# Attention and routed feed-forward: projection and routing of batch 0 placed between the heads of batch 1

**Profiler page.** The page is one execution under the profiler, slowest core; times in us unless marked ns, Lnnn a source line. Parts: engine busy times, 40 slices in busy tenths (PEclk is TensorE's granted clock), DMA queues, the critical chain, the costliest instruction groups (busy, mean ns, idle before and its releaser), DMA issues.

```text
span 950.1 us, 30730 instructions
## 1 busy us (share of the span) xinstructions
PE 802.4 (84%) x11729; PEld 551.3 (58%) x11729; DVE 682.6 (72%) x1184; ACT 535.1 (56%) x1007; POOL 609.1 (64%) x589
## 2 busy tenths in 40 slices
PE   1179997269999999999999999999999996099960
PEld 1179996125555555555555555555555786099960
DVE  6845467578788888888878888888887677345552
ACT  2366464146666666666666666666666543066730
POOL 3870244518888888888888888888888411750714
PEclk9999898579999999999999999999999997589985
DMA  9643121000000000000000000000000000142222
GB/s 255 181 148 99 40 67 51 20 0 3 3 2 0 0 0 0 0 0 1 2 3 3 3 1 0 0 0 0 0 0 2 2 2 2 63 141 79 75 68 57
DMA packets 50957, 32.59 MB, mean 34 GB/s; under 512 B 5448, under 2 KB 48624, under 8 KB 50880
## 3 DMA queue, kind: packets, MB, share of 16 engines
q1 hardware_dynamic: 46784, 23.10, 8.9%
q0 software_dynamic: 4096, 8.40, 2.9%
HBM read 17.00 MB, written 14.42 MB: 33 GB/s over the span
## 4 chain that ended last, share of the span: by engine, by line
PE 80%; POOL 7%; DVE 6%; issue 3%; DMA 2%; ACT 2%; POOLq 0%; ACTq 0%; SPq 0%; DVEq 0%
PE bank L1053 12%; PE bank L1052 12%; PE bank L1065 8%; PE duo L1040 7%; PE bank L1067 7%; PE bank L1069 7%; POOL sorted_in L472 4%; POOL heads L485 3%; PE bank L832 3%; PE bank L740 2%; PE bank L739 2%; PE bank L741 2%; PE duo L1018 2%; PE duo L1019 1%; PE bank L1115 1%
## 5 line engine op out<-in xcount | busy, mean ns | idle before, releaser
L1456 DVE TENSOR_REDUCE tilemax<-duo 128x1 f16<-128x1024 f32 x256 | 301.5, 1221 | 54.8 <-PE duo L1040 53.9
L526 POOL TENSOR_TENSOR work<-work 128x512 f16<-128x512 f32 x190 | 213.5, 1137 | 41.4 <-ACT work L704 41.4
L704 ACT ACTIVATE work<-bank 128x512 f32<-128x512 f32 x256 | 152.8, 597 | 94.4 <-PE bank L1053 94.4
L1053 PE MATMUL bank<-work,keys_h 128*128 128x512 f16 x512 | 194.2, 379 | 0.0
L1052 PE MATMUL bank<-work,uk 128*128 128x512 f16 x512 | 193.9, 379 | 0.0
L526 POOL TENSOR_TENSOR plow<-xl 128x512 f16<-128x512 f32 x126 | 142.4, 1152 | 45.0 <-ACT xl L704 45.0
L485 POOL DMA_INDIRECT heads<-sorted_out,slot x64 | 64.8, 1013 | 130.1 <-DMA sorted_out<-work 111.8
L1065 PEld LDWEIGHTS bank<-work 128*128 128x128 bf16 x1024 | 95.7, 97 | 44.5 <-issue 21.3
L1065 PE MATMUL bank<-work 128*128 128x65 f16 x1024 | 120.7, 193 | 0.0
L1067 PE MATMUL bank<-work 128*128 128x64 f16 x1024 | 120.7, 195 | 0.0
L1069 PE MATMUL bank<-work 128*128 128x65 f16 x1024 | 119.4, 191 | 0.0
(11 more groups left out here) (229 smaller groups left out, 2374.4 us busy)
## 6 DMA issues: line engine op xcount, KB each, us to landing
heads<-sorted_in SPq DMA_DIRECT2D x44, 128.0 KB, 2.5
sorted_out<-work SPq DMA_DIRECT2D x44, 128.0 KB, 1.9
heads<-ffn_w SPq DMA_DIRECT2D x8, 512.0 KB, 7.3
sorted_in<-work SPq DMA_DIRECT2D x24, 128.0 KB, 2.1
x<-attn_z SPq DMA_DIRECT2D x4, 256.0 KB, 4.4
sorted_in<-heads,slot POOLq DMA_INDIRECT x64, 2.2
heads<-sorted_out,slot POOLq DMA_INDIRECT x64, 2.5
work<-maxrows SPq DMA_DIRECT2D x64, 1.0 KB
```

The lines of the kernel that those rows point to most:

```text
L526: pool.tensor_tensor(plow[s % RING], prob[s % RING], hi, ALU.subtract).then_inc(plow_pool, 1)
L704: act.activation(prob[s % RING], bank[2 + s % 2][:, :], ACT.Exp, scale=SCALE).then_inc(exp_done, 1)
L1053: pe.matmul(bank[2 + s % 2][:, :], keys_h[:, k], q2[i][:, t], start=False, stop=True).then_inc(st_done, 1)
L1456: dve.tensor_reduce(tilemax[c][:, n:n + 1], extra(c, n + n // 2), AX.X, ALU.max).then_inc(smax_red, 1)
```

**Starting point.**

| | before |
|---|---|
| median of 3 runs | 950.32 us (949.52 to 951.66) |
| profiled execution, its own time | 951.85 us |
| its span | 950.1 us |
| TensorE matmul busy | 802.4 us (84%) |
| VectorE busy | 682.6 us (72%) |
| GpSimd busy | 609.1 us (64%) |
| ScalarE busy | 535.1 us (56%) |

**Computes.**

```python
def ffn(x):                                   # E = 8 experts, F = 512, TOP_K = 2
    logits = xf @ gate_w
    top_w, top_idx = jax.lax.top_k(logits, 2)
    top_w = softmax(top_w)
    combine = zeros((t, 8)).at[arange(t)[:, None], top_idx].add(top_w)
    h = gelu(einsum('td,edf->tef', xf, w1) + b1, approximate=False)
    y = einsum('tef,efd->ted', h, w2) + b2
    return einsum('ted,te->td', y, combine)

def attention(x):                             # q, k, v each through two products
    scores = einsum('bihd,bjhd->bhij', q, k) / sqrt(64)
    out = einsum('bhij,bjhd->bihd', softmax(scores), v)
    return out.reshape(b, n, 1024) @ fco_w + fco_b

x = x + 0.5 * ffn(layernorm(x))
x = x + attention(layernorm(x))
x = x + 0.5 * ffn(layernorm(x))
```

**Patch.** The projection of the eight tiles of batch 0 runs between heads 16 and 17, while all engines leave the attention for it. The rest of batch 0's way to its blocks is put into heads 24 to 31, one piece at the first step of a head: the root in head 24, the norm (on GpSimd) in 25, the turns in 26 and 27, logits and the first choice in 28, the second choice in 29, the weights' exponential in 30, counts and slots in 31. These heads are written out one by one where a loop held them; `xh` and `xl` serve the attention as buffers, so two tiles `early_xh` and `early_xl` hold the normalised batch 0. The sixteen transfers of half 2 stand behind GpSimd's last head, as in the kernel before, but their slots are known by then. Behind the last head only batch 1's eight tiles are projected; the turn of its second group, its logits, choice and slots become asides within the blocks of half 2.

```diff
+        ROOTS_IN, NORMS_IN, TURNS_IN, LOGITS_IN, ROUTER_IN, GAP_IN, COUNT_IN = 24, 25, (26, 27), 28, (28, 29), 30, 31
+        ALONE = 24
...
-        def run_heads(eng, head):
+        def run_heads(eng, head, between):
...
+            head(H, 0, (0, 1, 1, 1))
+            between()
+            head(H + 1, 1, (1, 1, 1, 1))
+            with eng.Fori(H // 2 + 1, ALONE // 2) as p:
+                head(2 * p, 0, (1, 1, 1, 1))
+                head(2 * p + 1, 1, (1, 1, 1, 1))
+            for h in range(ALONE, NH):
+                head(h, h % 2, (1, 1, 1, 1), last=h == NH - 1)
...
             def head(h, i, b, last=False):
                 for s in range(STEPS):
+                    if s == 0 and isinstance(h, int) and h == NORMS_IN:
+                        for g in range(2):
+                            ln_norm(2, g)
...
-            run_heads(pool, head)
-
-            for g in range(2):
-                ln_norm(2, g)
+            run_heads(pool, head, lambda: None)
+
             scatter(2)
             scatter(3)
...
+            run_heads(act, head, lambda: project_batch(0))
+            act.wait_ge(wcol_ready, 6)
+            project_batch(1)
+            ln_root(2, 2)
             ln_root(2, TG - 1)
-            gap_exp(2)
-            ln_high(2, TG - 2)
-            ln_high(2, TG - 1)
+            ln_high(2, 2)
+            blocks(2, aside=((1, lambda: ln_high(2, TG - 1)),))
+            blocks(3)
             gap_exp(3)
-            blocks(2)
-            blocks(3)
...
                     scores(h, i, b[1], s)
+                    if s == 0 and isinstance(h, int):
+                        if h in TURNS_IN + (LOGITS_IN, COUNT_IN):
+                            pe.wait_ge(head_ready, HALVES * h - 1)
+                        if h in TURNS_IN:
+                            turn_ln(2, TURNS_IN.index(h))
+                        if h == LOGITS_IN:
+                            logits(2)
+                        if h == COUNT_IN:
+                            count(2)
...
+            def early_project():
+
+                u_ = HALVES * (H + 1) - 1
+                pe.wait_ge(head_ready, HALVES * H)
+                pe.wait_ge(exp_done, STEPS * (H + 1))
+                pe.wait_ge(smax_red, TPG * (u_ + 3))
+                pe.wait_ge(q_lo, u_ + 4)
+                pe.wait_ge(maxrows_ready, u_ + 2)
+                project_batch(0)
+                pe.wait_ge(o_added, JB)
+
+            run_heads(pe, head, early_project)
+            for t in range(STEPS - LAG, STEPS):
+                values(NH - 1, BATCH - 1, t)
+            pe.wait_ge(head_ready, UNITS)
+            project_batch(1)
+            pe.wait_ge(o_added, NT)
+            turn_ln(2, 2)
+            blocks(2, aside=((1, lambda: turn_ln(2, TG - 1)), (4, lambda: logits(3)), (8, lambda: count(3))))
             blocks(3)
...
+                    if s == 0 and isinstance(h, int):
+                        if h == NORMS_IN:
+                            for g in range(2):
+                                ln_rstd(2, g)
+                        if h in TURNS_IN:
+                            ln_low(2, TURNS_IN.index(h))
+                        if h in ROUTER_IN:
+                            router(2, (ROUTER_IN.index(h),))
+                        if h == COUNT_IN:
+                            slots(2)
+                            weights(2)
...
+            def project_batch(b):
+
+                first = b * JB
+                if b == 0:
+                    dve.wait_ge(xbias_added, 1)
+                for n in range(first, first + JB, 2):
+                    turned_low(n, 0)
+                    if n > first:
+                        add_out(n - 1, 1)
+                        out_stats(n - 2)
+                    turned_low(n + 1, 1)
+                    add_out(n, 0)
+                    if n > first:
+                        out_stats(n - 1)
+                    if n - first == TPG:
+                        out_variance(b * 2)
+                        if b == 1:
+                            ln_norm(2, 2)
+                add_out(first + JB - 1, 1)
+                out_stats(first + JB - 2)
+                out_stats(first + JB - 1)
+                out_variance(b * 2 + 1)
+
+            run_heads(dve, head, lambda: project_batch(0))
+            normalise(UNITS - 1, NH - 1, 1)
+            project_batch(1)
+            ln_norm(2, TG - 1)
+            ln_low(2, 2)
+            blocks(2, aside=((1, lambda: ln_low(2, TG - 1)), (5, lambda: router(3, (0,))), (7, lambda: router(3, (1,))),
+                             (9, lambda: slots(3))))
+            blocks(3)
             weights(3)
-            blocks(2)
-            blocks(3)
```

More of the change, by code:

```diff
@@ L147, in macaron_block, with router_views @@
         zeros = view(7232, 512)
[L148 to L153, removed]
+        def router_views(at):
+            three = [view(at + i * NT * E, NT * E).rearrange("p (n e) -> p n e", e=E) for i in range(3)]
+            sel = view(at + 384, PICKS * NT * E).rearrange("p (r n e) -> p r n e", r=PICKS, e=E)
+            placed = view(at + 640, PICKS * PT * E).rearrange("p (r n e) -> p r n e", r=PICKS, e=E)
+            grid = [view(at + 768 + i * E * E, E * E).rearrange("p (a e) -> p a e", e=E) for i in range(3)]
+            slot32 = view(at + 960, PICKS * PT).rearrange("p (r n) -> p r n", r=PICKS)
+            passed = view(at + 1024, NB * (E - 1)).rearrange("p (b e) -> p b e", e=E - 1)
+            return *three, sel, placed, *grid, slot32, passed
+        ROUTER_AT = [512, 512, 3104, 512]
         g32 = [view(2048 + 512 * i, 512) for i in range(2)]
@@ L187, in macaron_block @@
         maxrows = [sb(f"maxrows{i}", [TPG, P], F16) for i in range(2)]
-        oh = [view(1024 * i, 512, F16) for i in range(2)]
-        ol = [view(1024 * i + 512, 512, F16) for i in range(2)]
+        oh = [view(3104 + 1024 * i, 512, F16) for i in range(2)]
+        ol = [view(3104 + 1024 * i + 512, 512, F16) for i in range(2)]
         x_in = [sem(f"x_in{i}") for i in range(TG)]
@@ L254, in ln_bank, with xh_of, xl_of @@
         def ln_bank(n, g):
+            if n == 2:
+                return bank[0] if g < 2 else bank[7]
             return bank[6 + g % 2]
+        def xh_of(n, g):
+            return early_xh[:, g * TGW:(g + 1) * TGW] if n == 2 and g < 2 else xh[:, g * TGW:(g + 1) * TGW]
+        def xl_of(n, g):
+            return early_xl[:, g * TGW:(g + 1) * TGW] if n == 2 and g < 2 else xl[:, g * TGW:(g + 1) * TGW]
         def eight_heads(m, n):
@@ L274, in logit_bank, with count_bank, turned_bank, out_bank @@
         def logit_bank(i):
-            return bank[5] if i < PARTS else bank[0]
+            return bank[(5, 5, 0, 7)[i]]
+        def count_bank(i):
+            return bank[(4, 4, 0, 7)[i]]
+        def turned_bank(i, c):
+            return bank[2 + 2 * i + c]
+        def out_bank(i):
+            return bank[6 + i][:, 0:D]
         def u_bank(i):
@@ L284, in extra @@
             return duo[(c + k) % 2]
-        def run_heads(eng, head):
+        def run_heads(eng, head, between):
             head(0, 0, (0, 0, 0, 0))
             head(1, 1, (0, 0, 0, 0))
[L290 to L298, removed]
+            with eng.Fori(1, H // 2 - 1) as p:
+                head(2 * p, 0, (0, 0, 0, 0))
+                head(2 * p + 1, 1, (0, 0, 0, 0))
+            head(H - 2, 0, (0, 0, 0, 1))
+            head(H - 1, 1, (0, 0, 1, 1))
+            head(H, 0, (0, 1, 1, 1))
[6 more added lines that the diff above has]
+                head(h, h % 2, (1, 1, 1, 1), last=h == NH - 1)
         def upto(most, n):
@@ L411, in _ @@
                     for g in range(NG):
-                        if part == 0 and g == 3:
+                        if part == 0 and g == (3, 9)[k]:
                             load_blocks(PARTS * k + 1)
@@ L462, in ln_norm, with scatter_tile @@
                 last.then_inc(xn_pool, 1)
+            def scatter_tile(i, t, r):
+                part = i % PARTS
+                pool.indirect_dma_start(
+                    out=sorted_in[part], out_offset=bass.IndirectOffsetOnAxis(ap=slot[:, i, r, t:t + 1], axis=0),
+                    in_=xnorm(i // PARTS * 2, part * PT + t), in_offset=None).then_inc(scattered[i], 16)
             def scatter(i):
@@ L471, in scatter @@
                     for r in range(PICKS):
-                        pool.indirect_dma_start(
-                            out=sorted_in[part], out_offset=bass.IndirectOffsetOnAxis(ap=slot[:, i, r, t:t + 1], axis=0),
-                            in_=xnorm(i // PARTS * 2, part * PT + t), in_offset=None).then_inc(scattered[i], 16)
+                        scatter_tile(i, t, r)
             def gather(i):
@@ L704, in head @@
                     act.activation(prob[s % RING], bank[2 + s % 2][:, :], ACT.Exp, scale=SCALE).then_inc(exp_done, 1)
+                    if s == 0 and isinstance(h, int):
+                        if h == ROOTS_IN:
+                            for g in range(2):
```

(102 more changed lines are left out.)

41 lines of the change are left out of this document (15 added, 26 removed).

**Estimate beforehand.** TensorE was taken to bound the attention (busy 548.5 of 550 us), and a chain of 80.6 us the stretch behind it. Sum: 950.3 - 51 + 22.3 + 13 + 6 = 941 us, between 931 and 953.

**Outcome.** Run time stayed within half a per cent, up by 0.48%.

| | before | after |
|---|---|---|
| median of 6 runs | 949.92 us (947.82 to 951.66) | 954.62 us (952.53 to 955.34) |
| profiled execution | 951.85 us | 953.68 us |
| its span | 950.1 us | 951.9 us |

The ratio is 1.0048, 95% interval 1.003 to 1.0067: the change makes the kernel slower by 0.48%, about 4.6 us.

A forecast was written before the change was run, and what follows sets the result against it.

The forecast's parts named there:

- The gain behind the last head: From the end of the last head to the first block product: 80.6 us before, said to fall by 51 us.
- The transfers: Behind the last head: 25.7 us from the first transfer to the first block product, said to hide behind the projection.
- The estimate of 29.5 us for the rest: Behind the last head: eight tiles' projection 20.3 us, 4 us of waiting, 5 us for norm, turn and splitting; about 29.5 us.
- norm, turn and splitting: Behind the last head, after the projection of the eight tiles: 5 us added.
- The 4 us allowed for the wait for ScalarE's root: Behind the last head: VectorE waits while ScalarE takes the third group's root only behind its last eviction; 4 us added.
- The early projection: Batch 0's projection put between heads: 20.3 us plus 2 us of draining, 22.3 us given back.
- the 13 us for the pieces in the heads: Heads 24 to 31: turns, logits, counts, norms, routing and two ScalarE function switches cost 13 us, slack absorbing only part.
- The blocks: In the blocks of the first half: the other half's turns, logits and routing cost about 6 us more.
- the second half's rows: Between the halves of the blocks: the second half's transfers should land just before they are needed.
- The strongest rival named in the prediction: Insertions stall heads for their whole length, second half's rows come late: 12 us more, 953 us; slower given 0.20.

**Why the prediction was wrong.**

The kernel was forecast to fall to 941 us and rose to 954.6 (ratio 1.0048). The main cause is that the pieces of batch 0's routing, put into heads 24 to 31, lengthened those heads by 22.1 us, where 13 us had been allowed. A second, smaller part is 9.9 us in the blocks where 6 had been allowed.

- The gain behind the last head was right. Forecast: the way from the last head to the first block product falls by 51 us. Measured: from 81.0 to 30.3 us, 50.7 less. The transfers did hide: the last was issued at 812.5 us, and the projection's last addition started at 820.7. The estimate of 29.5 us for the rest, from the end of the last division, came out at 29.9, by two errors that nearly cancel: the last addition started 25.8 us behind the last head where 24.3 had been summed, and norm, turn and splitting took 4.1 us instead of 5. The 4 us allowed for the wait for ScalarE's root was well sized:

```profile
813.53 0.18 DVE L1249 RECIPROCAL rstd<-sd 128x4 f32<-128x4 f32 x1 [4.13 <-ACT sd L586]
```

- The early projection was right, and a little dear: forecast 22.3 us, measured 20.3 (a half head, from one softmax division of VectorE to the next, of 27.77 us where it had 7.48).
- The step that failed is the 13 us for the pieces in the heads, "since the slack absorbs only part". It summed the lengths of the pieces, 16.4 us and two switches of ScalarE's function, and took VectorE's and GpSimd's idle shares as room into which a part of them would sink. The traces show that the price hung on where a piece stood, in three ways. First, eight norms in one burst of 6.4 us on GpSimd: TensorE ran dry behind them for 3.2 us and then at half its clock (granted clock 0.78 over 15.4 us, score products of 0.43 us for 0.21). With the same norms one at a time over two heads the half head fell from 15.46 to 9.08 us and the kernel's ratio to before from 1.0048 to 1.0001. Second, the turns, logits and counts stood at the first step of a head and borrowed an accumulator bank that VectorE had not emptied: 1.3 us of waiting, four times. With these pieces and the choices two steps later in the same heads the heads took 6.6 us less in all, and the ratio was 1.0008. Third, the choice's small operations on VectorE took up to 1.08 us beside GpSimd's, for 0.22. With GpSimd's operations cut to 8 columns there, the second choice took 1.63 us instead of 3.71, and its half head 8.50 instead of 11.96, a part of which is GpSimd's own shorter work.
- The blocks: the second half's rows were forecast to land just before they are needed. They came 5.2 us too late, and behind that gap the granted clock was 0.67 over 10.8 us. With the asides that lead to them (the other half's routing, done between blocks) moved some blocks earlier that gap vanished, and the blocks of both halves took 94.1 us instead of 97.7, with 87.8 before the change. The remaining 6 us over the kernel before are as much as the prediction had allowed for the asides, but that is no measure of the asides alone: the granted clock differs too (0.79 over the first 11.9 us of the blocks in the kernel before; 0.88 and 0.86 over the first 22.7 us with the asides earlier).
- The sum with measured terms: 950 - 50.7 + 20.3 + 22.1 + 1.1 + 9.9 = 952.7 us, against a profiled execution of 953.7 and a median of 954.6. The 1.1 us lie in a loop over heads 18 to 23, and why they cost more than before was not looked into; the 1.9 us to the median stay open too.
- The strongest rival named in the prediction (each insertion stalls the heads for its whole length and the rows come late, 12 us more, 953 us) came near the measured time: the pieces cost 9.1 us and the blocks 3.9 us more than allowed, 13.0 in all. The rows did come late. Its ground for the heads, that a piece costs its whole length there, was wrong: with all three placements mended (norms spread, pieces two steps later, asides earlier) the kernel took 940.3 us, ratio 0.9884, and the norms hid altogether. The forecast's terms then nearly hold: the pieces lengthen the heads by 11.0 us, the blocks take 94.7 us instead of 87.8, and the way behind the last head is 50.1 us shorter than before.
- That the routing inside the heads bought nothing as placed is shown by taking it out alone: with the early projection kept and batch 0's routing put behind the last head, the heads ended 22.1 us earlier, the way to the first block grew by only 18.6 us, and the kernel took 950.3 us, ratio 1.0008.

The choice's operations with two inputs took 0.96, 0.71 and 1.08 us beside GpSimd's operations, and the reduction in the same stretch 0.22 us. The Trainium skill states on the page "SBUF — State Buffer", in "Who interferes with whom", that a VectorE instruction with two inputs in SBUF, the on-chip memory of the tiles, contends with a GpSimd instruction that reads it, and that a reduction on this chip does not. The trace agrees with both.

**What to carry to other kernels.**

In a loop that one engine bounds and whose helpers run a few steps ahead, price an inserted piece by the longest time for which it holds a helper, against that lead: 0.8 us at a time was free, 6.4 us at once cost 6.0, the lower clock included. Look at which buffer the piece borrows and when its owner is done with it: two steps later took 6.6 us off the heads here. A stop of the bounding engine costs more than its length when the granted clock falls behind it. And before moving small VectorE work beside a busy GpSimd, read from the trace how long its two-input operations take there, not how long they take alone.

**What the runs showed of the hardware.**

After TensorE had been stopped for 3.2 us, its 512-column products followed each other at 0.43 us in the next four steps, then at 0.21: half the clock, 1.2 for 2.4 GHz. In the run with the norms spread, which never stopped it there, the granted clock stayed 1.00. Behind the gap of 5.2 us between the blocks of the two halves it was 0.67 over 10.8 us, and 1.00 in the run without that gap.

The same stop did not always cost the same: with 3.19 us of waiting for the same burst the granted clock over the half head was 0.78 in one execution and 0.88 in another, and the half head took 15.46 and 13.90 us.

A VectorE operation with two inputs on 64 columns took up to 1.08 us beside a GpSimd operation of 1.04 us, and 0.22 us with GpSimd's operations cut to 8 columns. Each of the three long ones ended within 0.1 us of the end of a GpSimd operation, so a row of such operations moved at GpSimd's pace; a reduction in the same stretch took 0.22 us.
